# Four preactivated convolutions on eight images: another order of loads, staging slots and edge products, and fewer idle products

## The chip, the cores and the metric

The kernel runs on one core of one Trainium2 chip. The metric is device time in microseconds (us); lower is better. The time before is the median of three runs.

## The reference

The input is 8 images of 16 channels and 512x512 pixels, f32. Four layers follow each other, each of the form x + conv(group_norm(x)), with 8 groups of 2 channels over the whole image and no affine part:

```
x = x + conv3x3_reflect(gn(x), sum_e softmax(mean(gn(x)) @ fc_w.T + fc_b)_e * w_e) + bias   # layer 0, weights mixed for each image
x = x + conv3x3_circular(gn(x), w1)                                                       # layer 1
x = x + conv3x3_circular(gn(x), w2)                                                       # layer 2
x = x + conv5_diagonal_zero_padded(gn(x), w3)                                             # layer 3, 5 taps on a diagonal
```

So a layer can't start before the mean and variance of the whole image that the layer before made are known, and layer 0 needs them of the raw image. The norm is folded into the weights (scaled by 1/deviation) and into an offset, and the residual into the weights as an identity.

## The kernel before

**Tiles.** An image lies in SBUF as 16 units. A unit is one slot of the tensor `image` [128 partitions, 25 slots, 4, 518]: 4 rows of each of 8 strips, 16 channels; a partition holds 4 rows of 512 pixels with a margin. A whole image is about 16 MB, so it stays in SBUF for its four layers, and slots are reused by hand: slots 0 to 15 hold layers 1 to 3, raw units come into `RAW_SLOTS`, and the remaining slots hold rows shifted by half a unit (`RING_SLOTS`, `FIRST_SLOTS`), captured seams (`CAPTURE_SLOTS`) and, in the last layer, output on its way out (`STAGE_SLOTS`).

**Square layers (0, 1, 2).** For each unit TensorE (line 871, `square_half`) makes two halves of products 64x32 by 64x512 from the unit and from its shifted rows into a PSUM ring of four. ScalarE evicts each half into `image` with an offset (line 531), VectorE takes its statistics (lines 643, 644), and GpSimd copies the wrapped edge columns (351, 352). The shifted rows are DMA copies from SBUF to SBUF of 32 partitions each, half of them issued by SyncE (261, 263), half by GpSimd (412, 414), three units ahead (`next_rows`).

**Last layer.** `ORDER` goes 0, 15, 14, ... 1. GpSimd first corrects the columns beyond each unit's ends (`level_unit`, lines 360 to 366). TensorE makes two halves (n = 0 to 31) of products a turn from `image` itself (line 900), ScalarE writes them into a staging slot (542 to 547), and SyncE stores the slot (295). `STAGE_SLOTS` has three, taken in rotation: turn t waits for the store of turn t-3. After half 7 (`EDGE_AFTER`) the products of the first output column of every unit follow (`edge_columns`, line 917), which read all units of the image; ScalarE evicts them (559, 562).

**The next image.** Units 0 to 4 (`EARLY`) are loaded in layer 2 into slots that nothing holds then. The others (`ARRIVAL`) come in during the last layer, each once the unit that held its slot has been used, and all but the first of them after `edge_conv`, the end of the edge products. VectorE takes their statistics (626) and aggregates them (714); `head` makes the routing and the mixed weights out of them (714 to 797, 750), with three small products (996, 1001, 1006) and an exponential on ScalarE (603), which stands behind the last eviction of the last layer. Copies for the first three units of the next image (`first_rows`) are issued among the last stores.

**Idle products.** `keep_busy` (line 981) multiplies constants into an unused place: 4 products once the last but two halves of a layer are evicted, 8 after the product that spreads the moments, and 16 after the routing product. TensorE goes through its instructions in order, so the products of the next layer come behind them. Each such product shows as two records in the trace.

**Before the loop.** GpSimd issues 16 loads; SyncE issues the constants and then, as units are padded, the row copies of the first three units; GpSimd issues its half of these after five units.

## Time and profile before

| | |
|---|---|
| Time, median of 3 runs | 3165.12 us (3161.77 to 3170.12) |
| The profiled execution's own time | 3170.7 us |
| Its span, first to last instruction | 3168.6 us |
| Mean granted TensorE clock | 0.987 |
| TensorE products (PE) | 2956.3 us, 93% |
| VectorE | 1487.5 us, 47% |
| ScalarE | 1161.7 us, 37% |
| GpSimd | 687.7 us, 22% |
| DMA | 687.27 MB, mean 217 GB/s |

A share is the busy time over the span, an average over stages with different limits. An image takes about 389 us: some 85, 83 and 110 us for the square layers, and the rest for the last layer with the head of the next image.

### The profile page before, as it was taken

How to read it: one execution, taken by the hardware profiler on the slowest of the kernel's cores; microseconds unless marked ns; L12 is line 12 of the kernel's file. 1: busy time of each engine (PE TensorE's matmuls, PEld its weight loads, DVE VectorE, ACT ScalarE, POOL GpSimd, SP SyncE). 2: the span in 40 equal slices, each digit the busy share in tenths (PEclk: the TensorE clock that was granted, in tenths of full speed). 3: DMA queues.
4: the chain of work that ended last, by engine and by line, in shares of the span. 5: the costliest groups of instructions: out<-in, count | busy, mean ns of one | idle time of the engine just before them, and what ended most of it. 6: DMA issues, size and time to landing. Idle time of an engine off the chain costs nothing.

```text
span 3168.6 us, 123001 instructions
## 1 busy us (share of the span) xinstructions
PE 2956.3 (93%) x52302; PEld 1476.5 (47%) x52302; DVE 1487.5 (47%) x2696; ACT 1161.7 (37%) x1147; POOL 687.7 (22%) x2122
## 2 busy tenths in 40 slices
PE   0999979999899997999989999899998999899999
PEld 0355534554345543454435554345433455445545
DVE  5544445444455444554445544454534545445441
ACT  0443334433334233343333334333333433434334
POOL 2222212222122221221212222122122221222211
PEclk9999999999999999999999999999999999999999
DMA  8777588774977658777587775876768766787645
GB/s 269 208 191 190 164 335 214 191 198 163 334 201 207 194 189 311 194 204 208 189 313 188 186 227 223 279 189 178 224 237 271 188 185 201 286 249 188 172 121 215
DMA packets 115294, 687.27 MB, mean 217 GB/s; under 512 B 30976, under 2 KB 31616, under 8 KB 34048
## 3 DMA queue, kind: packets, MB, share of 16 engines
q0 software_dynamic: 56320, 339.54, 35.9%
q1 hardware_dynamic: 58368, 339.40, 35.1%
q8 instruction: 412, 6.75, 0.9%
q14 instruction: 194, 1.59, 0.1%
HBM read 136.95 MB, written 134.49 MB: 86 GB/s over the span
## 4 chain that ended last, share of the span: by engine, by line
PE 85%; DMA 9%; DVE 2%; issue 2%; ACT 1%; POOL 0%; SPq 0%; DVEq 0%; another core or an unknown queue 0%; ACTq 0%; POOLq 0%
PE psum L871 69%; PE psum L900 8%; DMA image<-x 6%; PE psum L981 6%; DMA out<-image 3%; ACT image L547 1%; DVE stats L656 1%; ACT image L523 1%; DVE raw_stats L626 0%; PE psum L917 0%; DVE agg L714 0%; PE psum L990 0%; DMA image<-image 0%; PE psum L962 0%; POOL image L449 0%
## 5 line engine op out<-in xcount | busy, mean ns | idle before, releaser
L871 PE MATMUL psum<-image,square_w 64*32 64x512 f32 x40960 | 2212.5, 589 | 1.0 <-DMA image<-image 1.0
L871 PEld LDWEIGHTS psum<-image,square_w 64*32 64x32 f32 x40960 | 1082.7, 106 | 1100.9 <-issue 1097.8
L531 ACT ACTIVATE image<-psum,square_offset 128x1024 f32<-128x1024 f32 x720 | 803.7, 1116 | 1452.9 <-PE psum L871 1296.6
L643 DVE BATCH_NORM_STATS2 stats<-image 128x6 f32<-128x512 f32 x720 | 499.4, 694 | 1009.2 <-ACT image L531 1003.0
L900 PE MATMUL psum<-image,diagonal_w 64*32 64x512 f32 x8192 | 473.6, 600 | 81.6 <-ACT image L547 79.0
L412 POOL DMA_DIRECT2D image<-image x360 | 178.5, 496 | 1521.4 <-PE psum L871 827.6
L644 DVE BATCH_NORM_STATS2 stats<-image 128x6 f32<-128x512 f32 x720 | 487.0, 676 | 0.0
L626 DVE BATCH_NORM_STATS2 raw_stats<-image 128x6 f32<-128x512 f32 x512 | 315.1, 679 | 327.9 <-DMA image<-x 314.4
L547 ACT ACTIVATE image<-psum,offset 128x1024 f32<-128x1024 f32 x232 | 250.9, 1112 | 357.1 <-PE psum L900 172.2
L900 PEld LDWEIGHTS psum<-image,diagonal_w 64*32 64x32 f32 x8192 | 175.5, 107 | 360.6 <-issue 208.3
L981 PE MATMUL psum<-expert_w,ones 128*128 128x288 f32 x832 | 235.1, 439 | 0.0
L981 PEld LDWEIGHTS psum<-expert_w,ones 128*128 128x128 f32 x832 | 166.2, 205 | 64.7 <-issue 19.3
L414 POOL DMA_DIRECT2D image<-image x360 | 177.2, 492 | 20.3 <-issue 18.1
L378 POOL DMA_DIRECT2D image<-x x112 | 61.5, 549 | 251.3 <-PE psum L900 149.1
L351 POOL COPY image<-image 128x4 f32<-128x4 f32 (+1 forms) x256 | 52.7, 206 | 244.0 <-ACT image L531 195.6
L373 POOL TENSOR_TENSOR root<-var_eps,minus_half 128x1 f32<-128x1 f32 x32 | 18.0, 561 | 332.3 <-DVE var_eps L734 240.8
L996 PE MATMUL psum<-agg,group_avg_sb 128*128 128x1 f32 x18 | 4.2, 304 | 79.7 <-DVE agg L714 79.6
L523 ACT ACTIVATE image<-psum,square_offset 128x512 f32<-128x512 f32 x48 | 33.0, 688 | 55.1 <-PE psum L871 55.1
L352 POOL COPY image<-image 128x4 f32<-128x4 f32 x256 | 50.5, 197 | 0.0
L342 POOL COPY image<-image 128x4 f32<-128x4 f32 x128 | 25.5, 199 | 88.0 <-DMA image<-x 87.8
L996 PEld LDWEIGHTS psum<-agg,group_avg_sb 128*128 128x128 f32 x18 | 3.5, 243 | 87.5 <-issue 66.9
L652 DVE BATCH_NORM_STATS2 stats<-psum 128x6 f32<-128x512 f32 x48 | 33.5, 699 | 18.9 <-PE psum L871 18.5
(90 smaller groups left out, 587.2 us busy)
## 6 DMA issues: line engine op xcount, KB each, us to landing
image<-image SPq DMA_DIRECT2D x752, 259.0 KB, 5.2
image<-image POOLq DMA_DIRECT2D x744, 259.0 KB, 5.2
image<-x POOLq DMA_DIRECT2D x128, 1036.0 KB, 11.9
out<-image SPq DMA_DIRECT2D x128, 1024.0 KB, 12.2
image<-image POOLq DMA_DIRECT2D x16, 194.2 KB, 4.2
image<-image SPq DMA_DIRECT2D x16, 194.2 KB, 5.7
image<-image POOLq DMA_DIRECT2D x32, 64.8 KB, 4.5
image<-image SPq DMA_DIRECT2D x16, 64.8 KB, 6.4
```

What stands on the lines that cost most here:

```text
L378: pool.dma_start(slot_run(native(0, u)), dram_unit(x, following, u)).then_inc(raw_in[u], DMA)
L412: pool.dma_start(rows_of(shifted(layer, u), SIDE, Q), rows_of(native(layer, u), SIDE + Q, Q)).then_inc(upper_in[ring_of(u)], DMA)
L414: pool.dma_start(rows_of(shifted(layer, u), SIDE + Q, Q), rows_of(native(layer, u + 1), SIDE, Q)).then_inc(upper_in[ring_of(u)], DMA)
L523: nc.scalar.activation(image[:, u, 2 * m, at:at + W], psum[:, n % 4, 0, :], ACT.Identity, bias=square_offset[:, :], scale=1.0).then_inc(fi ...
L531: nc.scalar.activation(image[:, u, 2 * m:2 * m + 2, at:at + W], psum[:, n % 4, :, :], ACT.Identity, bias=square_offset[:, :], scale=1.0).t ...
L547: nc.scalar.activation(stage_half(turn, 2 * m, 2), psum[:, n % TURNS, :, :].rearrange("p h w -> p (h w)"), ACT.Identity, bias=offset[:, 0: ...
L626: last = nc.vector.bn_stats(raw_stats[:, u, k, :], image[:, slot, k, PAD:PAD + W])
L643: nc.vector.bn_stats(stats[:, u, 2 * m, :], image[:, u, 2 * m, at:at + W])
L644: nc.vector.bn_stats(stats[:, u, 2 * m + 1, :], image[:, u, 2 * m + 1, at:at + W]).then_inc(stats_done, 1)
L871: last = nc.tensor.matmul(psum[Q * cg:Q * cg + Q, n % 4, h, :], *p[t], start=(t == 0), stop=(t == taps(layer) - 1), tile_position=(SIDE * ...
L900: last = nc.tensor.matmul(psum[Q * k:Q * k + Q, n % TURNS, h, :], diagonal_weights(from_h, block), image[SIDE * from_h:SIDE * from_h + SID ...
L981: nc.tensor.matmul(out, ones[:, :], expert_w[:, 0, :], start=True, stop=True, skip_group_check=True)
```

## The change

Seven edits in one.

- `IDLE_BEFORE`, `IDLE_BEHIND`, `IDLE_HEAD` go from 4, 8, 16 to 3, 5, 5.
- Before the loop, the row copies of the first three units are issued after the loads: SyncE waits until 15 units are padded, GpSimd issues its own after padding them. The order of units in `EARLY` is another.
- VectorE copies the columns that the edge products read into `edge_taps` (the memory of `stats`), once all units are corrected (`edge_kept`). The edge products read this copy and move from behind half 7 to behind half 21. GpSimd's loads wait for the copy instead of for the edge products.
- Unit 14's raw slot is 18 instead of 15; slot 15 becomes a staging slot. So two units (15 and 14) are loaded while the columns are corrected.
- Unit 5 is no longer loaded in the last layer. In layer 2 it is read ahead into slot 20 for its statistics alone (`peek_next`, `peek_statistics`), unit 0 is loaded over it later (`load_over_peek`), and unit 5 is loaded a second time into slot 6 at the start of layer 0 (`load_late`).
- There are four staging slots, and `TURN_STAGE` gives each turn's: slot 6 serves turn 12 alone, and a turn waits for the store of the last turn with the same slot (turn 2 for 0, turn 15 for 13, the others for the one three or four back).
- `flat_diagonal`, 14 small products for the offset, goes ahead of half 0.

Cut to its core (the register computations of the same waits on SyncE's side are left out):

```diff
 SLOTS = 25
-RAW_SLOTS = (20, 21, 22, 23, 24, *range(6, UNITS), 19)
-FIRST_SLOTS = (5, 4, 3, *(16, 17, 18) * 4)
+RAW_SLOTS = (20, 21, 22, 23, 24, *range(6, UNITS - 1), 18, 19)
+FIRST_SLOTS = (5, 4, 3, *(16, 17, 15) * 4)
 PAD = 4
...
 CAPTURE_SLOTS = (21, 22, 19)
-STAGE_SLOTS = (16, 17, 18)
+STAGE_SLOTS = (16, 17, 15, 6)
 STAGES = len(STAGE_SLOTS)
-EARLY = (0, 1, 2, 3, 4)
-EARLY_AT = (1, 3, 5, 7, 9)
-ARRIVAL = (15, 14, 13, 12, 11, 10, 9, 8, 7, 6, 5)
+TURN_STAGE = (0, 1, 0, 2, 1, 0, 2, 1, 0, 2, 1, 0, 3, 2, 1, 2)
+LATE = (5,)
+PEEKED = (5,)
+PEEK_SLOTS = (20,)
+PEEK_AT = ((2, 0),)
+EARLY = (4, 2, 3, 1, 0)
+EARLY_AT = (1, 3, 5, 8, 10)
+ARRIVAL = (15, 14, 13, 12, 11, 10, 9, 8, 7, 6)
 BUFS = 4
...
 DIAGONAL_COLS = 8 * Q
-EDGE_AFTER = 7
+EDGE_AFTER = 21
+EDGE_TAPS = 6
 EDGE_COLS = 4 * UNITS + len(SEAM_REPLACES)
...
 WHOLE, LAST_PART = 0, 1
-IDLE_BEFORE, IDLE_BEHIND, IDLE_HEAD = 4, 8, 16
+IDLE_BEFORE, IDLE_BEHIND, IDLE_HEAD = 3, 5, 5
 DIRECT = HALVES - 2
...
         def stage_rows(turn):
-            return slot_run(STAGE_SLOTS[turn % STAGES])[:, 0:K * W]
+            return slot_run(STAGE_SLOTS[TURN_STAGE[turn]])[:, 0:K * W]
+        def first_lower(img, u):
+            return img * (LAYERS * HALVES) - HALVES + (2 * ORDER.index(FIRST_SLOTS[u] - 1) + 2)
         def padded_level(img, layer, units):
-            return img * UNITS + (UNITS if layer == 0 and units > len(EARLY) else units)
+            if layer > 0:
+                return img * UNITS + units
+            return img * UNITS + (len(EARLY) if units <= len(EARLY) else UNITS)
...
             sp.dma_start(eye_dg[:, :], eye_diagonal).then_inc(wide_in, DMA)
+            sp.wait_ge(padded[0], UNITS - 1)
             for u in range(RING):
...
+            def peek_next(img, j):
+                following = nc.s_assert_within(img + 1, 1, N_IMG - 1, skip_runtime_bounds_check_because="only images before the last come here")
+                level = pool.to_reg(conv_level(img, 0, HALVES - 1))
+                pool.wait_ge(filled, 1)
+                pool.wait_ge(conv_done, level)
+                pool.dma_start(slot_run(PEEK_SLOTS[j]), dram_unit(x, following, PEEKED[j])).then_inc(peeked[j], DMA)
+            def load_over_peek(img, u, j):
+                level = pool.to_reg(raw_stats_level(img + 1, j + 1))
+                pool.wait_ge(filled, 1)
+                pool.wait_ge(raw_stats_done, level)
+                load_next(img, u)
+            def load_late(img, u):
+                b = STAGE_SLOTS.index(native(0, u))
+                level = pool.to_reg(img * (out_uses(b) * DMA))
+                pool.wait_ge(filled, 1)
+                pool.wait_ge(x_out[b], level)
+                pool.dma_start(slot_run(native(0, u)), dram_unit(x, img, u)).then_inc(raw_in[u], DMA)
             def load_after(img, u, layer, n):
...
             pool.wait_ge(filled, 1)
+            for u in (*EARLY, *ARRIVAL, *LATE):
+                pool.dma_start(slot_run(native(0, u)), dram_unit(x, 0, u)).then_inc(raw_in[u], DMA)
             for u in (*EARLY, *ARRIVAL):
-                pool.dma_start(slot_run(native(0, u)), dram_unit(x, 0, u)).then_inc(raw_in[u], DMA)
-            for u in EARLY:
                 reflect_raw(0, u)
...
                 next_rows(0, 0, u)
-            for u in ARRIVAL:
+            for u in LATE:
                 reflect_raw(0, u)
...
                         capture(img, 2)
+                    if layer == 0:
+                        with pool.If(img > 0):
+                            load_late(img, LATE[0])
                     for u in range(UNITS):
+                        if layer == 0 and u == 1:
+                            with pool.If(img > 0):
+                                reflect_raw(img, LATE[0])
                         if u + RING < UNITS - 1:
...
                                 capture(img, 1)
+                        if (layer, u) in PEEK_AT:
+                            with pool.If(img < N_IMG - 1):
+                                peek_next(img, PEEK_AT.index((layer, u)))
                         if layer == 2 and u in EARLY_AT:
+                            early = EARLY[EARLY_AT.index(u)]
                             with pool.If(img < N_IMG - 1):
-                                load_after(img, EARLY[EARLY_AT.index(u)], 1, HALVES - 1)
+                                if native(0, early) in PEEK_SLOTS:
+                                    load_over_peek(img, early, PEEK_SLOTS.index(native(0, early)))
+                                else:
+                                    load_after(img, early, 1, HALVES - 1)
                         if layer == 2 and u - 4 in EARLY_AT:
...
                     level_unit(img, n, u)
-                    if n == 2:
+                    if n in (2, 3):
                         with pool.If(img < N_IMG - 1):
-                            load_after(img, ARRIVAL[0], LAST - 1, HALVES - 1)
+                            load_after(img, ARRIVAL[n - 2], LAST - 1, HALVES - 1)
                 with pool.If(img < N_IMG - 1):
...
                     pool.wait_ge(filled, 1)
-                    pool.wait_ge(edge_conv, level)
-                    for i, u in enumerate(ARRIVAL[1:]):
+                    pool.wait_ge(edge_kept, level)
+                    for i, u in enumerate(ARRIVAL[2:]):
                         load_after(img, u, LAST, 2 * ORDER.index(native(0, u) - 1) + 1)
-                        if i >= 2:
-                            reflect_raw(img + 1, ARRIVAL[i - 2])
-                    for u in range(RING):
-                        first_rows(img + 1, u)
+                        if i >= 1:
+                            reflect_raw(img + 1, ARRIVAL[i - 1])
+                    first_rows(img + 1, 0)
+                    first_rows(img + 1, 1)
+                    first_rows(img + 1, 2)
                     for u in ARRIVAL[-3:]:
...
                     turn = n // 2
-                    if n % 2 == 0 and turn >= STAGES:
-                        level = act.to_reg(img * (out_uses(turn % STAGES) * DMA) + turn // STAGES * DMA)
+                    if n % 2 == 0:
+                        b = TURN_STAGE[turn]
+                        uses = TURN_STAGE[:turn].count(b)
+                        if uses > 0:
+                            level = act.to_reg(img * (out_uses(b) * DMA) + uses * DMA)
+                            act.wait_ge(filled, 1)
+                            act.wait_ge(x_out[b], level)
+                        else:
+                            with act.If(img > 0):
+                                level = act.to_reg(img * (out_uses(b) * DMA))
+                                act.wait_ge(filled, 1)
+                                act.wait_ge(x_out[b], level)
+                    if n == 2 * TURN_STAGE.index(2):
+                        level = act.to_reg(img + 1)
                         act.wait_ge(filled, 1)
-                        act.wait_ge(x_out[turn % STAGES], level)
-                    elif n % 2 == 0:
-                        with act.If(img > 0):
-                            level = act.to_reg(img * (out_uses(turn % STAGES) * DMA))
-                            act.wait_ge(filled, 1)
-                            act.wait_ge(x_out[turn % STAGES], level)
+                        act.wait_ge(edge_kept, level)
                     out_half(img, n)
...
                 raw_statistics(u, native(0, u))
+            def peek_statistics(img, j):
+                level = dve.to_reg(img * DMA + DMA)
+                dve.wait_ge(filled, 1)
+                dve.wait_ge(peeked[j], level)
+                raw_statistics(PEEKED[j], PEEK_SLOTS[j])
...
                         half_statistics(img, layer, n)
+                    if (layer, (n - 6) / 2) in PEEK_AT:
+                        with dve.If(img < N_IMG - 1):
+                            peek_statistics(img, PEEK_AT.index((layer, (n - 6) // 2)))
                     if layer == 2 and n - 6 in [2 * u for u in EARLY_AT]:
...
             nc.vector.memset(offset[:, :], 0.0).then_inc(out_done, 1)
-            for u in (*EARLY, *ARRIVAL):
+            for u in (*EARLY, *ARRIVAL, *LATE):
                 dve.wait_ge(raw_in[u], DMA)
...
                 move_diagonal(img, n)
+                level = dve.to_reg(img * UNITS + UNITS)
+                dve.wait_ge(filled, 1)
+                dve.wait_ge(padded[LAST], level)
+                nc.vector.tensor_copy(edge_taps[:, :, :, :], image[:, 0:UNITS, :, 0:EDGE_TAPS]).then_inc(edge_kept, 1)
                 with dve.If(img < N_IMG - 1):
...
                 return nc.tensor.matmul(psum[Q * k:Q * k + Q, 3, h, to:to + n], diagonal_weights(from_h, block),
-                                        image[SIDE * from_h:SIDE * from_h + SIDE, from_u:from_u + n, from_k, at:at + 1].rearrange("p u c -> p (u c)"),
+                                        edge_taps[SIDE * from_h:SIDE * from_h + SIDE, from_u:from_u + n, from_k, at:at + 1].rearrange("p u c -> p (u c)"),
                                         start=start, stop=True, tile_position=(SIDE * from_h, Q * k), skip_group_check=True)
...
                 pe.wait_ge(offset_done, img + 1)
-                pe.wait_ge(padded[LAST], img * UNITS + UNITS)
+                pe.wait_ge(edge_kept, img + 1)
                 inner = {(0, 0): (0, 15), (0, 1): (1, 14), (1, 0): (0, 15), (1, 1): (0, 14)}
...
                 pe.wait_ge(weights_done, layer_level(img, LAST))
+                flat_diagonal()
                 for n in range(HALVES):
                     diagonal_half(img, n)
-                    if n == 0:
-                        flat_diagonal()
                     if n == EDGE_AFTER:
```

## Rows read from the trace of the kernel before

**Rows 1.** The page's costliest groups: busy us, mean ns, idle before, releaser.

```profile
L871 PE MATMUL psum<-image,square_w 64*32 64x512 f32 x40960 | 2212.5, 589 | 1.0 <-DMA image<-image 1.0
```

**Rows 2.** Stretches: length, busy of PE, PEld, DVE, ACT, POOL, clock, DMA share, GB/s.

```profile
25.00:40.00 15.00, 0.00 (x0) 0.00 (x0) 5.05 (x10) 0.00 (x0) 0.32 (x2) 1.00 1.01 238
40.00:57.00 17.00, 0.00 (x0) 0.00 (x0) 16.86 (x28) 0.00 (x0) 2.21 (x14) 1.00 1.01 420
260.00:367.00 107.00, 107.00 (x2025) 56.03 (x2013) 54.40 (x90) 34.88 (x32) 16.63 (x40) 1.00 0.62 176
1545.00:1570.00 25.00, 21.74 (x524) 9.45 (x516) 3.07 (x7) 12.21 (x17) 9.39 (x40) 0.93 0.71 270
1570.00:1615.00 45.00, 36.32 (x656) 11.96 (x639) 22.88 (x38) 19.41 (x19) 8.83 (x29) 1.00 1.01 411
1622.00:1628.00 6.00, 5.59 (x13) 4.16 (x14) 1.66 (x8) 2.39 (x4) 0.00 (x0) 0.50 1.01 322
1629.00:1634.00 5.00, 5.00 (x51) 3.72 (x58) 0.69 (x3) 0.00 (x0) 0.00 (x0) 1.00 0.89 343
```

**Rows 3.** Order of time at the start of layer 2, image 0 (start, us, engine, line).

```profile
252.39 4.13 PE L981 MATMUL psum<-expert_w,ones 128*128 128x288 f32 x16
254.83 0.35 DVE L750 SCALAR_TENSOR_TENSOR square_w<-w_in,scale,eye_sq 128x128 f32<-128x128 f32 x1
256.45 3.67 PE L871 MATMUL psum<-image,square_w 64*32 64x512 f32 x64
```

**Rows 4.** Order of time in the last layer and head, image 3.

```profile
1552.75 0.27 POOL L366 TENSOR_TENSOR image<-kept,beyond 128x40 f32<-128x40 f32 x1
...
1558.50 1.70 PE L917 MATMUL psum<-image,diagonal_w 64*32 64x15 f32 x143
...
1563.30 0.27 PE L917 MATMUL psum<-image,diagonal_w 64*32 64x1 f32 x17 [3.10 <-issue]
...
1564.55 1.27 POOL L378 DMA_DIRECT2D image<-x  x2 [11.53 <-PE psum L917]
...
1622.86 10.74 PE L981 MATMUL psum<-expert_w,ones 128*128 128x288 f32 x32
...
1624.27 2.12 ACT L547 ACTIVATE image<-psum,offset 128x1024 f32<-128x1024 f32 x2 [6.52 <-DMA out<-image]
...
1629.48 0.42 DVE L750 SCALAR_TENSOR_TENSOR square_w<-mixed_w,scale,eye_sq 128x192 f32<-128x192 f32 x1
...
1633.53 0.37 PE L962 MATMUL psum<-raw_mean,square_w 64*32 64x1 f32 x24
```

**Rows 5.** Order of time before the first product.

```profile
39.91 19.82 DVE L626 BATCH_NORM_STATS2 raw_stats<-image 128x6 f32<-128x512 f32 x32 [5.58 <-DMA image<-x]
...
61.48 2.47 DVE L626 BATCH_NORM_STATS2 raw_stats<-image 128x6 f32<-128x512 f32 x4 [1.75 <-DMA image<-x]
...
74.19 0.50 PE L962 MATMUL psum<-raw_mean,square_w 64*32 64x1 f32 x24 [3.91 <-DVE square_w L750]
```

**Rows 6.** Order of time at the end of the kernel.

```profile
3162.26 0.42 DVE L750 SCALAR_TENSOR_TENSOR square_w<-mixed_w,scale,eye_sq 128x192 f32<-128x192 f32 x1
...
3167.42 0.37 PE L962 MATMUL psum<-raw_mean,square_w 64*32 64x1 f32 x24
```

**Rows 7.** Output store of turn 13, image 3, and its time to landing.

```profile
L295 SPq DMA_DIRECT2D out<-image x1: 348/348/348, 1612.7 to 1612.7; - x1
...
DMA to landing us min/median/max: 16.9/16.9/16.9
```

**Rows 8.** The seam of rows 4 in images 0 and 6.

```profile
452.21 2.12 ACT L547 ACTIVATE image<-psum,offset 128x1024 f32<-128x1024 f32 x2 [5.91 <-DMA out<-image]
...
466.09 0.37 PE L962 MATMUL psum<-raw_mean,square_w 64*32 64x1 f32 x24
...
2788.64 2.12 ACT L547 ACTIVATE image<-psum,offset 128x1024 f32<-128x1024 f32 x2 [6.19 <-DMA out<-image]
...
2797.89 0.37 PE L962 MATMUL psum<-raw_mean,square_w 64*32 64x1 f32 x24
```

23 lines of the change are left out of this document (13 added, 10 removed).

## Prediction

> **What bounds the kernel now.** I read the page's costliest groups first, then a table of stretches, then the order of instructions at each seam between stages. The group of the 3x3 products (line 871) is 2212.5 us busy in a span of 3168.6 and sat idle 1.0 us in all [rows 1]: inside the three square layers TensorE is the bound and waits for nobody, while the DMA engines are only 0.62 busy in layer 2 [rows 2]. So what the change adds there (one load read ahead in layer 2, its statistics, the late load before layer 0) has cover; what can move the time lies in the seams: before the first product, between two layers, and the last layer with the head of the next image.
>
> The last layer differs. From 1570 to 1615 the DMA engines are 1.01 busy at 411 GB/s while TensorE works 36.3 of 45 us [rows 2]: DMA is the bound there. But from 1545 to 1570 they are only 0.71 busy, 7.3 us unused out of 25 [rows 2]. The order of instructions says why: GpSimd finished the column corrections at 1552.75+0.27, and then waited for the edge columns of TensorE before it issued the next load at 1564.55; the last of those edge products started at 1563.30 after 3.10 us of issue gap [rows 4].
>
> The seams themselves end on products that compute nothing. Between layers the weights are ready at 254.83+0.35 = 255.18, the idle products run on, and the layer's first product starts at 256.45 [rows 3]. At the head of an image the weights are ready at 1629.48+0.42 = 1629.90, but the 16 idle products, begun at 1622.86, hold TensorE until 1633.53 [rows 4].
>
> **The change part by part.** The base is the profiled execution, 3170.7 us, of which 3168.6 is the span and 2.1 lies around it. It is 5.6 us above the median of the runs, 3165.1, and I take that off at the end.
>
> *Eight products behind the moments become five (three before them instead of four).* Eight take 4.13 us [rows 3], 0.52 each. Three fewer end 1.55 us sooner, at 254.97, which is 0.21 before the weights. So what is gained is the slack between weights and first product, not the whole 1.55: 256.45-255.18 = 1.27 for layer 2 [rows 3]; layers 1 and 3 repeat the pattern with 1.29 and 1.06, and so do the other seven images. Less about 0.05 each for the start, 3.5 us an image, times 8: **28 us**. Bounds: 0 and 3 x 1.55 x 8 = 37. The one fewer ahead of the moments is covered by the wait for the statistics: nothing.
>
> *Sixteen products at the head become five, at the end of the last image.* Weights at 3162.26+0.42 = 3162.68, flat products at 3167.42 [rows 6]. Five products end by 3161.5 even at half clock, so TensorE starts behind the weights: **4.7 us** (bounds 4 and 5).
>
> *First image: shifted rows behind the loads.* Before, SyncE puts six row copies among the loads. From 25 to 40 the DMA engines are full at only 238 GB/s, against 420 from 40 to 57 when loads run alone [rows 2]: 15 us moved two loads, which at 420 take 4.9, so the six copies cost 10 us of load time. VectorE waited for it, 5.58 us before 39.91 and 1.75 before 61.48, and ended its statistics at 61.48+2.47 = 63.95 [rows 5]. After the change the sixteen units come 2.5 us apart. VectorE needs 16 x 2.47 = 39.5 us from 13.2, its first start, on, so it cannot end before 52.7. The copies now start when fifteen units are padded, about 46.5 (the last unit's 61.5 less the 10 and two spacings), and share with the sixteenth load, which may cost it up to 3 us: end 52.7 to 55.5, gain 8.5 to 11.3, I take **10**. The twelve copies (1.1 to 1.7 us of DMA time each, by the same rows) then lie under the head, 10.3 us long from 63.95 to 74.19 [rows 5], and under the first two units; the order of unit loads costs nothing, as the statistics need them all. If the cover were gone, unit 0's four copies (some 7 us from 47) would still be in by 56, before TensorE's start at 64.
>
> *Last layer and head, seven times.* Here are the edge copy, the two early loads, the fewer loads and the other staging order.
> (a) Loads start sooner. The first two (units 15, 14) go out within the column corrections, since unit 14 now has slot 18, which no one stages in. The others wait for the copy of the edge taps: VectorE after 1553.0, half a microsecond (128 columns took 0.35 and 192 took 0.42 [rows 3, 4]; this is 384), instead of 1564.55. From then on each turn offers a load and a store, 4.9 us of DMA work in 3.4 of TensorE's, so the engines fill from about 1558. Of 7.3 us unused I expect 3.2 to remain: 4.1 back (0 to 7).
> (b) One load less in the stage: 2.5 us (1036 KB at 420 GB/s [rows 2]).
> (c) The staging order. Turn 12 has a stage slot of its own, and turns 13 and 14 wait for the stores of turns 9 and 10. But turn 15 waits for the store of turn 13, two turns back, where it waited for that of turn 12. ScalarE started turn 15 at 1624.27, 6.52 us after it could, on that store [rows 4]. One store more (2.4), one row copy (1.1) and a share of the late load (1.2), which GpSimd issues as soon as turn 12's store is in, now stand ahead of the deciding landing: 4.7 back.
> So the deciding store lands 4.1+2.5-4.7 = 1.9 us sooner.
> (d) What follows that landing. Before, from ScalarE's turn 15 to the flat products it was 1633.53-1624.27 = 9.3 us; in the other images 13.9 (the first) to 9.3 (the last), mean of seven 11.5 [rows 4, 8]. In the long ones the raw statistics came last; their load now leaves one turn sooner in a queue one load shorter, so they don't. With five idle products it is 1629.90+0.05-1624.27 = 5.7 everywhere. Gain 5.8.
> (e) The clock. Between 1622 and 1628 TensorE's granted clock was 0.50 [rows 2], that is 1.2 of 2.4 GHz, after it had waited for the head's small results; from 1629 it was 1.00 [rows 2], so it came back 5 to 6 us after the idle products began and under them. With five, and TensorE idle again until the weights, layer 0 pays: some 5.4 us at half rate, 2.7 us lost (0 to 3).
> The edge columns at half 21 instead of 7 take the same 5 us of TensorE (1558.50 to 1563.57 [rows 4]), now where it idles 1.25 us a turn and each queue holds 10 us of backlog; nothing, unless that backlog runs dry (rival below). The flat products ahead of half 0 move 0.5 us of TensorE and give the offset 2 us sooner: the first store leaves sooner, which turn 2, now waiting for store 0, uses up. VectorE's extra wait for the corrections holds back only unit 15's statistics, 3 us of work in a stage where it is half idle.
> Sum: 1.9+5.8-2.7 = 5.0, times 7: **35 us**. Bounds: nothing (a lost, c in full), and 9 an image (no clock loss, 1.3 more of a).
>
> *Layers 0 to 2.* One load and four statistics (2.5 us of VectorE) an image in layer 2, at 0.62 DMA [rows 2]; the late load must be in and padded before unit 4's rows, 10 us into layer 0, and is issued some 10 us ahead of it: nothing. Queued behind its wait on GpSimd are the rows of unit 4 on and the wrap of unit 0; a unit takes TensorE 5.2 us and three are ready, so it would have to be 10 us late to cost anything.
>
> Total 28+4.7+10+35 = 78. 3170.7-78 = 3093, less 5.6: **3088 us**.
>
> The Trainium skill ("TensorE: Matmul & The Clock Gate", section "Part 1: The HAM clock gate") speaks against such a cut: it says that TensorE sits at half clock by default and only sustained activity releases it. By that rule item (e) stands at its upper end, 3 us, and the sum would be 3090. The trace agrees so far: the clock was at half there and rose under the products.
>
> **Rivals.**
> *The stage gives nothing:* the deciding store lands no sooner or later, and the half clock eats what (d) gives. For it: turn 13's store, the one that now decides, took 16.9 us from 1612.7 to its landing at 1629.6 [rows 7], 5.5 later than turn 12's. Against: 7 us of unused DMA. 3165-43 = 3122.
> *The stage gives its full 9 an image:* no clock loss, should the clock come back under the five products, and little DMA time left unused. 3165-43-63 = 3059.
> *The clock falls between layers too:* the 0.2 us gaps of the three seams, with two waits around them, bring half clock into 24 layer starts, 2.7 us each, 65 us: 3088+65 = 3153. Against: from 1570 to 1615 the clock was 1.00 with TensorE 0.8 busy [rows 2].
> *Slower: the reuse two turns back.* Place: ScalarE's turn 15. If transfers start no sooner and store 13 lands at 1629.6 as now, layer 0 starts at 1629.6+5.7+2.7 = 1638.0 against 1633.5, 4.5 later, and the total is 3165-43+31 = 3153, still faster. It decides from 6.1 an image, when store 13 lands after 1631.2. The edge columns could do that: their 3.1 us issue gap arose with DMA half free, and at half 21 it is full; 5 us more in front of stores 11 to 13 with the queue run dry gives 3165-43+7x9.5 = 3188.
>
> **How the numbers follow.** Forecast (3072 to 3104) 0.50; stage nothing (3104 to 3140) 0.20; stage full (3050 to 3072) 0.16; clock between layers 0.04; the slower one 0.07; no change that can be told 0.03. The range to leave out about 2 in 10: 3060 to 3122. About 0.3% (9.5 us) is what a measurement of this kernel can tell from no change. Faster 0.90, same 0.03, slower 0.07.
>
> **What the profile after would show.** First product near 64 instead of 74. The first product of layers 1 to 3 within 0.1 us of their weights. In the last layer loads from about 1553 in this count, DMA share over 0.8 in its first 25 us, and the wait of ScalarE for an output store before turn 15 as the last long wait. Half clock in the first microseconds of layer 0. The forecast is wrong if that last wait is longer than 8 us after stores have been late, if the edge products' gap exceeds some 8 us, or if layer 0 to 2 show TensorE waiting for row copies.

## Result and the profile after

| | before | after |
|---|---|---|
| Time, median | 3167.12 us (3161.77 to 3170.12) | 3134.86 us (3124.30 to 3138.47) |
| The profiled execution and its span | 3170.7, 3168.6 us | 3135.3, 3133.2 us |
| Mean granted TensorE clock | 0.987 | 0.974 |

These are medians of four runs each. The ratio is 0.9894, interval 0.9867 to 0.9922: faster by 32 us, about 1%, where 78 were forecast. The time lies above the range that was forecast. The two spans differ by 35.4 us; all that follows is worked out from their traces.

A stage lasts from its layer's first product to that of the next, with the seam in it, so that these are longer than the 85, 83 and 110 us of products alone. "Landing" is when turn 12's or 13's store is in, counted from the start of the last layer; means over the seven images that have a next one.

| us | before | after |
|---|---|---|
| first product | 74.5 | 61.8 |
| layer 0, images 1 to 7 | 90.0 | 90.8 |
| layer 1 | 90.16 | 88.99 |
| layer 2 | 117.6 | 117.25 |
| last layer with the head | 91.1 | 88.9 |
| store 12, store 13 in | **79.1**, 84.9 | 74.2, **82.7** |
| last image, last layer to the end | 73.1 | 72.3 |

Bold is the store that turn 15 waits for. The sum: start 12.7, layer 1 8 x 1.17 = 9.4, layer 2 2.6, last layer 7 x 2.2 = 15.1, end 0.8; layer 0 takes 5.1 back.

The page's groups after (columns as in [rows 1]):

```profile
L944 PE MATMUL psum<-image,square_w 64*32 64x512 f32 x40960 | 2228.1, 592 | 5.3 <-issue 3.9
...
L685 DVE BATCH_NORM_STATS2 raw_stats<-image 128x6 f32<-128x512 f32 x512 | 313.8, 678 | 219.8 <-DMA image<-x 206.8
...
L599 ACT ACTIVATE image<-psum,offset 128x1024 f32<-128x1024 f32 x232 | 254.0, 1114 | 382.3 <-DMA out<-image 199.9
```

The 3x3 products are 15.6 us more busy than in [rows 1] for the same count (592 against 589 ns). Some 13 of these are the half clock at the start of layer 0, 1.9 us in each of seven images. They idle only 5.3 us, so nothing added to layers 0 to 2 holds them for long. ScalarE waits 199.9 us for output stores, 25 an image.

Before the first product, order of time (line 819 was 750, line 1035 was 962; to be read beside [rows 5]):

```profile
51.39 1.89 DVE L783 BATCH_NORM_AGGREGATE agg<-raw_stats 128x2 f32<-128x384 f32 x1
...
61.52 0.50 PE L1035 MATMUL psum<-raw_mean,square_w 64*32 64x1 f32 x24 [3.91 <-DVE square_w L819]
```

The statistics end at 51.4 instead of 63.95, and the flat products start at 61.52 instead of 74.19.

Start of layer 2, image 0, after, as [rows 3]:

```profile
238.97 2.67 PE L1054 MATMUL psum<-expert_w,ones 128*128 128x288 f32 x10
...
241.41 0.35 DVE L819 SCALAR_TENSOR_TENSOR square_w<-w_in,scale,eye_sq 128x128 f32<-128x128 f32 x1
241.86 0.66 PE L944 MATMUL psum<-image,square_w 64*32 64x512 f32 x8 [0.22 <-issue]
```

The weights are ready at 241.76 and the product starts 0.10 later, where 1.27 lay between them before.

The seam of [rows 4] after, TensorE:

```profile
1562.18 1.18 PE L990 MATMUL psum<-stats,diagonal_w 64*32 64x15 f32 x106
1567.00 0.93 PE L990 MATMUL psum<-stats,diagonal_w 64*32 64x14 f32 x54 [3.65 <-issue]
1567.78 19.68 PE L973 MATMUL psum<-image,diagonal_w 64*32 64x512 f32 x320
...
1591.15 2.67 PE L1054 MATMUL psum<-expert_w,ones 128*128 128x288 f32 x10
1605.05 0.49 PE L1035 MATMUL psum<-raw_mean,square_w 64*32 64x1 f32 x24 [11.22 <-DVE square_w L819]
```

and ScalarE:

```profile
1529.74 1.12 ACT L599 ACTIVATE image<-psum,offset 128x1024 f32<-128x1024 f32 x1 [3.31 <-DMA out<-image]
...
1580.71 1.11 ACT L599 ACTIVATE image<-psum,offset 128x1024 f32<-128x1024 f32 x1 [0.32 <-PE psum L973]
...
1584.14 1.12 ACT L599 ACTIVATE image<-psum,offset 128x1024 f32<-128x1024 f32 x1 [0.60 <-PE psum L973]
1599.37 2.12 ACT L599 ACTIVATE image<-psum,offset 128x1024 f32<-128x1024 f32 x2 [14.12 <-DMA out<-image]
1601.38 0.29 ACT L662 ACTIVATE expd<-logits,top 128x3 f32<-128x3 f32 x1
```

The line to see is the one with 14.12 us: all other turns of the layer are evicted by 1585.3, the logits have been ready since 1592.1, and both the last eviction and the exponential behind it wait for the store of turn 13. From the eviction's start to the flat products it is 1605.05-1599.37 = 5.68. Turn 2 (first row) now waits for store 0.

That store, issue and landing, then stretches of the changed kernel (columns as in [rows 2]):

```profile
L309 SPq DMA_DIRECT2D out<-image x1: 1982/1982/1982, 1583.8 to 1583.8; - x1
...
DMA to landing us min/median/max: 15.4/15.4/15.4
```

```profile
1517.00:1542.00 25.00, 24.04 (x459) 8.35 (x458) 5.67 (x12) 13.62 (x15) 12.28 (x51) 1.00 0.79 296
...
1565.00:1572.00 7.00, 4.88 (x94) 2.19 (x102) 3.86 (x7) 2.55 (x7) 0.00 (x0) 0.53 1.01 424
...
1589.90:1599.10 9.20, 2.92 (x12) 2.04 (x12) 1.14 (x6) 0.00 (x0) 0.59 (x1) 0.84 0.96 317
...
1605.00:1608.00 3.00, 2.95 (x56) 1.07 (x64) 0.32 (x2) 0.00 (x0) 0.00 (x0) 0.50 0.44 181
1608.00:1611.00 3.00, 3.00 (x49) 0.85 (x40) 0.00 (x0) 0.49 (x1) 0.00 (x0) 0.70 0.07 27
1611.00:1614.00 3.00, 3.00 (x64) 0.90 (x56) 1.29 (x2) 1.54 (x2) 0.00 (x0) 1.00 0.02 5
```

Between the landing of store 12 (1589.9) and that of store 13 (1599.2) the engines moved 9.2 us x 317 GB/s = 2.9 MB. A store is 1.0 MB, and six row copies of 259 KB, 1.6 MB, landed in between; the rest belongs to transfers that landed later. Over the seven images 3 to 7 copies landed there, 5.3 on the mean. The rows from 1605 on show the half clock at layer 0: 0.50 and then 0.70. The row from 1565 on, 0.53, shows it once more, behind the edge products.

### The profile page after: what moved, and what is told of

It reads as the page before. It is cut to its first block, busy times and chain, and to the rows that moved or that the text cites. A ratio compares the mean times of both kernels' runs of the same rounds, so it can differ in the third digit from the quotient of the medians.

```text
span 3133.2 us, 122354 instructions
## 1 busy us (share of the span) xinstructions
PE 2882.4 (92%) x51934; PEld 1394.8 (45%) x51934; DVE 1487.2 (47%) x2704; ACT 1162.8 (37%) x1147; POOL 688.3 (22%) x2129
## 3 DMA queue, kind: packets, MB, share of 16 engines
q1 hardware_dynamic: 58368, 339.40, 35.4%
## 4 chain that ended last, share of the span: by engine, by line
PE 82%; DMA 9%; issue 3%; DVE 2%; ACT 2%; SPq 1%; POOL 0%; DVEq 0%; ACTq 0%; POOLq 0%
PE psum L944 70%; PE psum L973 9%; DMA out<-image 8%; ACT image L599 2%; PE psum L1054 1%; DMA image<-x 1%; DMA image<-image 1%; DVE stats L722 1%; ACT image L575 1%; SPq L277 1%; PE psum L990 0%; PE psum L1063 0%; PE psum L1035 0%; POOL image L487 0%; SPq L275 0%
## 5 line engine op out<-in xcount | busy, mean ns | idle before, releaser
L599 ACT ACTIVATE image<-psum,offset 128x1024 f32<-128x1024 f32 x232 | 254.0, 1114 | 382.3 <-DMA out<-image 199.9
L1054 PE MATMUL psum<-expert_w,ones 128*128 128x288 f32 x464 | 140.9, 452 | 0.0
L1054 PEld LDWEIGHTS psum<-expert_w,ones 128*128 128x128 f32 x464 | 91.8, 208 | 42.8 <-issue 19.3
L575 ACT ACTIVATE image<-psum,square_offset 128x512 f32<-128x512 f32 x48 | 33.0, 688 | 55.1 <-PE psum L944 55.1
L367 POOL COPY image<-image 128x4 f32<-128x4 f32 x256 | 50.1, 196 | 0.0
L580 ACT ACTIVATE image<-psum,square_offset 128x512 f32<-128x512 f32 x48 | 33.0, 688 | 25.6 <-DVE stats L718 22.9
```

The source lines that it names most:

```text
L575: nc.scalar.activation(image[:, u, 2 * m, at:at + W], psum[:, n % 4, 0, :], ACT.Identity, bias=square_offset[:, :], scale=1.0).then_inc(fi ...
L599: nc.scalar.activation(stage_half(turn, 2 * m, 2), psum[:, n % TURNS, :, :].rearrange("p h w -> p (h w)"), ACT.Identity, bias=offset[:, 0: ...
L1054: nc.tensor.matmul(out, ones[:, :], expert_w[:, 0, :], start=True, stop=True, skip_group_check=True)
```

## The experiments

Ten kernels. Each ratio is to the kernel before as it ran beside them. Stages and landings of each, by the same reckoning:

| us | median | ratio to before | last layer | layer 0 | store 12, 13 in |
|---|---|---|---|---|---|
| idle products alone (on the kernel before) | 3118.6 | 0.9846 (0.9830 to 0.9863) | 86.0 | 89.9 | 78.6, 84.7 |
| the same and first copies behind the loads | 3105.4 | 0.9805 (0.9787 to 0.9822) | 86.0 | 89.7 | 79.1, 84.7 |
| the same and edge copy, edge products late | 3110.6 | 0.9815 (0.9792 to 0.9839) | 85.5 | 91.0 | 78.9, 85.3 |
| changed kernel, edges after half 7 | 3146.2 | 0.9937 (0.9920 to 0.9953) | 91.4 | 90.2 | 78.8, 85.2 |
| changed, turn 15 in slot 16 | 3116.7 | 0.9838 (0.9821 to 0.9854) | 80.4 | 96.6 | 74.0, 82.6 |
| changed, turn 13 in slot 16 | 3092.1 | 0.9755 (0.9731 to 0.9779) | 83.0 | 90.8 | 73.9, 81.6 |
| changed, stores first | 3116.2 | 0.9838 (0.9815 to 0.9861) | 85.0 | 91.2 | 70.9, 78.8 |
| turn 13 in slot 16, stores first | 3093.0 | 0.9762 (0.9740 to 0.9784) | 84.2 | 90.0 | 71.6, 79.6 |
| changed, 16 idle products at the head | 3126.5 | 0.9877 (0.9858 to 0.9897) | 88.0 | 89.8 | 74.3, 81.8 |
| turn 13 in slot 16, 9 at the head | 3096.2 | 0.9775 (0.9755 to 0.9794) | 84.1 | 89.1 | 73.3, 80.4 |

**The small parts by themselves.** First the kernel before with the new numbers of idle products:

```diff
-IDLE_BEFORE, IDLE_BEHIND, IDLE_HEAD = 4, 8, 16
+IDLE_BEFORE, IDLE_BEHIND, IDLE_HEAD = 3, 5, 5
```

> Kernel before with the fewer idle products alone (3, 5, 5 instead of 4, 8, 16), nothing else of the change. By the prediction's own terms: 28 us in the seams between layers, 4.7 at the end, and at each head what follows the last wait: 11.5 to 5.7, less some 2 for the half clock, but only partly where the raw statistics come last (three of seven images): 2 to 4 us an image, 14 to 28 in all. Theory A (the other edits gave a gain at the start and nothing in the last layer): 3167 - 50 = 3117 (3105 to 3125), so below the changed kernel, and the other edits together cost 5 to 30 us net of the 12.7 they gave at the start. Theory B (the other edits carried the stage, and the products at the head hid the clock): 3140 or more.

Measured: 3118.6 us (3115.8 to 3119.9), theory A. One line gives 48 us, more than the whole change. Its last layer is 5.0 shorter than before, with store 12 where it was.

Then, on top of it, the first image's row copies behind the loads:

```diff
             sp.dma_start(eye_dg[:, :], eye_diagonal).then_inc(wide_in, DMA)
+            sp.wait_ge(padded[0], UNITS - 1)
             for u in range(RING):
                 next_rows(0, 0, u)
...
-            for u in EARLY:
+            for u in (*EARLY, *ARRIVAL[:-1]):
                 reflect_raw(0, u)
             for u in range(RING):
                 next_rows(0, 0, u)
-            for u in ARRIVAL:
+            for u in ARRIVAL[-1:]:
                 reflect_raw(0, u)
```

> Kernel before with the fewer idle products and with the first image's row copies behind its loads, nothing else. The start gave 12.7 us in the trace of the changed kernel (first product 61.8 instead of 74.5). Theory A (the parts add): 3118.6 - 12 = 3106 (3101 to 3112), some 28 us under the changed kernel, which is then what the last-layer edits cost in all. Theory B (the start gains less without the other order of units or gives it back in layer 0): 3112 to 3120.

Measured: 3105.4 us (3104.0 to 3109.2), theory A, first product at 61.6. So these two parts give 62 us, and the rest of the change costs 29. By the stages the last layer takes 2.9 us more an image than here, 20 in seven, layer 0 takes 1.1 more, 8 in seven, and the end of the kernel 2.5.

**The edge products.** On that kernel, the edge copy with the later edge products:

```diff
-EDGE_AFTER = 7
+EDGE_AFTER = 21
+EDGE_TAPS = 6
...
-                    pool.wait_ge(edge_conv, level)
+                    pool.wait_ge(edge_kept, level)
...
-                                        image[SIDE * from_h:SIDE * from_h + SIDE, from_u:from_u + n, from_k, at:at + 1].rearrange("p u c -> p (u c)"),
+                                        edge_taps[SIDE * from_h:SIDE * from_h + SIDE, from_u:from_u + n, from_k, at:at + 1].rearrange("p u c -> p (u c)"),
```

> As the one with fewer idle products and the later row copies, and also the edge copy: edge products read it and stand behind half 21, GpSimd's loads wait for the copy; three staging slots in rotation, no read ahead, no late load, unit 14 in slot 15 as before. Theory A (the copy lets loads go sooner and turn 15 still waits for turn 12's store, so 2 to 4 us an image are gained, less 2 at the end): 3106 - 20 = 3086 (3078 to 3098). Theory B (edge products at half 21 stall TensorE for 5 us just where stores 11 and 12 should go, and eat the gain): 3100 to 3115.

Measured: 3110.6 us (3103.7 to 3116.3), in theory B's range. Unused DMA time in the layer's first 25 us fell from 7.4 to 5.7, so the loads did go out sooner, but store 12 landed at 78.9 instead of 79.1. The last layer itself is 0.6 us shorter, so theory B's reason is not borne out in full: the 5 us lie in the end of the kernel, 4.0 longer, and in layer 0, 1.3 longer on the mean and 95.2 in one image. What made that one long was not tried.

And the changed kernel with its edge products early again:

```diff
-EDGE_AFTER = 21
+EDGE_AFTER = 7
```

> Changed kernel with the edge products back behind half 7, still read from the copy. Theory A (at half 21 they stall ScalarE and with it the stores of turns 11 to 13, since the queue runs nearly dry there): the store of turn 13 lands 1 to 4 us sooner in the stage; at the end of the kernel 2 us: 3135 - 7*2.5 - 2 = 3115 (3105 to 3128). Theory B (their place costs nothing, the backlog covers it): loads start later by the 5 us of TensorE at half 7, total 3133 to 3150.

Measured: 3146.2 us (3144.6 to 3148.5), theory B's range: at half 7 they cost 11 us more than at half 21. Store 12 lands 4.6 later and store 13 2.5 later. The end of the kernel is 3.0 shorter (69.25 from the last layer on).

**The deciding wait.** The changed kernel with turn 15 in a slot whose store is long in:

```diff
-TURN_STAGE = (0, 1, 0, 2, 1, 0, 2, 1, 0, 2, 1, 0, 3, 2, 1, 2)
+TURN_STAGE = (0, 1, 0, 2, 1, 0, 2, 1, 0, 2, 1, 0, 3, 2, 1, 0)
```

> Changed kernel with one number changed: turn 15 stages in slot 16, whose last store (turn 11) is four turns back, instead of slot 15, whose last store is that of turn 13. Theory A (the wait for store 13 sets the head): in the changed kernel ScalarE was ready for turn 15 some 14 us before that store landed (1599.16 in image 3). Without the wait its last halves, the exponential and the weights move ahead until the chain of the raw statistics bounds them: top is ready at 1592.1, weights 3.6 us later at 1595.7, layer 0 at 1596 instead of 1605.4. 9 us in image 3, some 6 to 9 in each, 7 images: 3135 - 55 = 3080 (3065 to 3095), and the stretch from the first product of the last layer to that of layer 0 falls from 88.9 to 80 to 83 us. Theory B (the stage is bound by the sum of the DMA work, whoever waits for it): layer 0 then waits for row copies instead; total 3130 to 3140, and TensorE shows waits for copies in the first units of layer 0.

Measured: 3116.7 us (3113.2 to 3118.3), in neither range. The last layer fell from 88.9 to 80.4, so the wait for store 13 was worth 8.5 us an image. But layer 0 grew from 90.8 to 96.6: slot 16 is also where the shifted rows of unit 3 go, and they now wait for the very last store. So theory A had the last layer right and theory B the waits in layer 0. The page's group and a row of TensorE show it:

```profile
L944 PE MATMUL psum<-image,square_w 64*32 64x512 f32 x40960 | 2229.3, 592 | 45.6 <-DMA image<-image 39.3
```

```profile
1610.43 5.89 PE L944 MATMUL psum<-image,square_w 64*32 64x512 f32 x80 [3.96 <-DMA image<-image]
```

So the wait is moved, and 39.3 us of it come back here. Turn 13 in that slot leaves turn 15 free and gives the slot back two stores sooner:

```diff
-TURN_STAGE = (0, 1, 0, 2, 1, 0, 2, 1, 0, 2, 1, 0, 3, 2, 1, 2)
+TURN_STAGE = (0, 1, 0, 2, 1, 0, 2, 1, 0, 2, 1, 0, 3, 0, 1, 2)
```

> Changed kernel with one number changed: turn 13 stages in slot 16 (last store that of turn 11) instead of slot 15, so turn 15, still in slot 15, waits for the store of turn 9 and not of turn 13. Turn 15 in slot 16 had cut the last layer to 80.4 us but made the rows of unit 3, which go to slot 16, wait for the last store: layer 0 grew to 96 us. Theory A' (both are the same thing, a last store read by someone too early): here unit 3's slot is freed by turn 13's store and unit 5's by turn 15's, so the last layer is 81 to 83 us and layer 0 stays at 90 to 91 us: 3135 - 7*7 = 3086 (3078 to 3098). Theory B' (the DMA work itself bounds the seam, wherever the wait stands): layer 0 grows to 94 us or more by waits for row copies, or the last layer stays over 86: 3110 or more.

Measured: 3092.1 us (3086.3 to 3098.4), theory A', 43 us under the changed kernel and 2.4% under the one before. The last layer is 83.0. ScalarE, image 3:

```profile
1562.00 3.12 ACT L599 ACTIVATE image<-psum,offset 128x1024 f32<-128x1024 f32 x3 [4.42 <-DMA out<-image]
...
1568.72 1.11 ACT L599 ACTIVATE image<-psum,offset 128x1024 f32<-128x1024 f32 x1 [0.60 <-PE psum L973]
1573.48 0.30 ACT L662 ACTIVATE expd<-logits,top 128x3 f32<-128x3 f32 x1 [3.65 <-DVE top L854]
```

The wait of 4.42 is now at turn 13, and the last evictions and the exponential wait for TensorE and VectorE. Of the 43 us the last layer gives 5.9 in each of seven images, 41.

**Why store 13 is late.** SyncE issues the row copies of turns 12 to 14 ahead of the store of the same turn. The next kernel moves nothing but that order:

```diff
                 for turn in range(UNITS):
+                    store(img, turn)
                     if 12 <= turn < 12 + RING:
                         with sp.If(img < N_IMG - 1):
                             first_rows(img + 1, turn - 12)
-                    store(img, turn)
```

> The changed kernel with SyncE's row copies for the next image one place later: each pair goes out behind the store of its turn instead of ahead of it (turns 12, 13, 14), so two fewer copies stand ahead of the store of turn 13, the deciding one; all else is the same, the amount moved too. Theory A (what keeps turn 13's store 8.5 us behind turn 12's is the row copies that share the DMA engines with it, five or so at 1.1 to 1.4 us): two copies fewer bring its landing 2 to 3 us forward, that much in each of seven last layers, 14 to 20 us in all, if the copies that go later are still in before the layer's first unit needs them: about 3117. Rival B (the engines serve both queues and all that is queued side by side, so that the order within one queue moves no landing): within 5 us of the changed kernel, 3130 to 3137.

Measured: 3116.2 us (3111.2 to 3118.2), theory A, 19 us under the changed kernel. Store 13 is in 3.9 us sooner, and the last layer is 3.9 shorter. On the mean of the seven images 1.5 of the 3.9 lie ahead of its issue, which comes at 66.3 instead of 67.8 from the start of the layer, and 2.4 between issue and landing, 12.5 instead of 14.9. Store 12 comes forward too, by 3.3. Its ScalarE wait and that store, to be read beside the 14.12 and 15.4 above:

```profile
1589.17 2.12 ACT L599 ACTIVATE image<-psum,offset 128x1024 f32<-128x1024 f32 x2 [9.81 <-DMA out<-image]
```

```profile
L309 SPq DMA_DIRECT2D out<-image x1: 1657/1657/1657, 1576.8 to 1576.8; - x1
...
DMA to landing us min/median/max: 12.1/12.1/12.1
```

The same order where nothing waits for store 13:

> The version with turn 13 in slot 16 (3092 us earlier, last layer 83.0 on the mean), with SyncE's row copies for the next image behind the store of their turn. There ScalarE's turn 13 waits for the store of turn 11, ahead of which no such copy stands, and turn 15 waits for nothing. Theory A: nothing to gain in the last layer, and the rows of the first unit come one store (2.4 us) later, still under the head: 3087 to 3097. Rival B (the copies are the last to arrive at layer 0 already): layer 0 starts or stalls up to 2.4 us later an image, 3092 to 3109.

Measured: 3093.0 us (3088.2 to 3097.9): nothing gained, as theory A has it. Store 13 is in sooner here too (79.6 against 81.6), by 2.0 where it was 3.9 in the other pair of kernels, but no wait hangs on it.

**The clock.** The changed kernel with the old 16 products at the head, and the version with turn 13 in slot 16 with 9:

```diff
-IDLE_BEFORE, IDLE_BEHIND, IDLE_HEAD = 3, 5, 5
+IDLE_BEFORE, IDLE_BEHIND, IDLE_HEAD = 3, 5, 16
```

> Changed kernel with 16 idle products at the head again, 5 elsewhere. Layer 0 began at half clock for 3 to 5 us in each of seven images. Theory A: the head now waits some 12 us for ScalarE, so 16 products (8 to 11 us from 1591) end before the weights at 1605 and cost nothing; they bring the clock up, and layer 0 gets 1.9 us shorter in each image; at the end of the kernel they cost 4 to 5 us. 3135 - 13 + 5 = 3127 (3120 to 3133). Theory B (the loss in layer 0 is of another kind: row copies that come late behind the late load): layer 0 as long as in the changed kernel, total 3138 to 3142.

> As the one with turn 13 in slot 16, and 9 idle products at the head instead of 5. Theory A' (the head now waits for its own small results alone, 5 us from the routing product to the weights): 5 products at half clock, 1 us each, end with the weights; 9 end 2 to 4 us behind them, and save 1 to 2 us of half clock in layer 0: 0 to +2 us an image, 3 to 4 at the end: 10 us (3 to 18) slower than with 5. Theory B' (ScalarE still waits for stores there): 5 to 12 us faster than with 5.

Measured: 3126.5 us (3121.0 to 3131.5) and 3096.2 (3092.8 to 3099.9), in the ranges of theories A and A'. In both traces layer 0 gets shorter, by 1.0 and 1.7 us an image. In the first that costs nothing, since TensorE has 11.22 us to wait there anyway in image 3; its time is under the changed kernel's, but the two intervals of the ratio overlap. By the granted clock the 16 products bring back 0.8 of the 1.9 us. In the second the last layer gets 1.1 longer, and the times can't be told apart. There most of the 1.7 is not the clock: with five products that kernel lost only 0.35 us an image to it in layer 0. The rest is mostly waits for row copies, which made one layer 0 of the seven 96.3 us long. The head of image 3 with five idle products, that long layer 0 behind it, and the clock of its first stretch:

```profile
1572.45 5.15 PE L1054 MATMUL psum<-expert_w,ones 128*128 128x288 f32 x10
1577.53 0.43 PE L1035 MATMUL psum<-raw_mean,square_w 64*32 64x1 f32 x24
...
1598.40 1.96 PE L944 MATMUL psum<-image,square_w 64*32 64x512 f32 x16 [4.89 <-DMA image<-image]
```

```profile
1577.50:1580.50 3.00, 3.00 (x81) 1.50 (x88) 0.32 (x2) 0.00 (x0) 0.00 (x0) 0.96 0.82 290
```

TensorE doesn't idle ahead of the layer, and the granted clock is 0.96 where the changed kernel has 0.50 and 0.70.

## Why the prediction was wrong

*The deciding wait was named, its size was not.* What failed is step (c), what the staging order costs, priced at 4.7 us. Its parts were one store (2.4), one row copy (1.1) and a share of the late load (1.2). Store 13 landed 8.5 behind store 12. The share of the late load is next to nothing: GpSimd issued it at 1597.21, 2 us before that landing, and 0.3 to 2.7 us before it in the seven images. The copies are not one but 5.3 on the mean. As an estimate from the prediction's own prices, 2.4 for the store and 5.3 times 1.1 for the copies make 8.2. A copy ahead also holds SyncE itself. In image 3 turn 13 is evicted at 1580.71+1.11 = 1581.82, and its store goes out at 1583.79, as SyncE issues a row copy until 1583.48. From that eviction to the issue it is 0.2 us on the mean before, 2.4 after and 1.0 with stores first. Moving each pair of copies behind its store brought the landing 3.9 us forward in one pair of kernels and 2.0 in another. And taking turn 15's wait away, by turn 13 in slot 16, gave 3092 us. That this is 4 from the forecast doesn't make the other terms right. The prediction had a warning in its own rows: store 13 was 5.5 behind store 12 in the kernel before [rows 7], and this stood with a rival instead of in the sum. On the mean it is 5.8, but already the 5.5 are 0.8 more than 4.7. That alone is 0.8 x 7 = 6 us. The whole of (c) is 3.8 short, 27 us in seven images. Of the other 3.0 an image the landings of image 3 say this much: stores 12 and 13 went out 5 us apart in both kernels, but six copies landed between the two stores after and three before. Why the copies fall there was not tried by itself.

*(a) the sooner loads.* 4.1 were forecast, 1.9 came back in the first 25 us (7.5 to 5.6 unused). What kept the rest unused was not tried; turn 2 now waits for store 0 [the first row of ScalarE after]. (a) and (b) should have brought store 12 forward by 6.6; it came 4.9 sooner. The kernel with the edge copy alone shows (a) without the rest: 1.7 less unused, and a landing 0.2 sooner. The changed kernel with the edge products at half 7 has the load less and the staging slots, and its store 12 is in at 78.8, 0.3 sooner than before. So neither half of the change moves the landing alone, and both together bring 4.9; the terms (a) and (b) do not add as they were added. They fell 1.7 short together, 12 us in seven images.

*The edge products* were put at nothing in the stage, and that does not hold. In image 3 they take 5.8 us with their gap, from 1562.18 on, and the granted clock from 1565 to 1572 is 0.53, some 3 us lost. ScalarE's turns 11 to 14 wait for TensorE then and for no store. What that adds to the landing is not shown: with the edge products at half 7 store 13 goes out 1.1 sooner on the mean and lands 2.5 later.

With (a), (b) and (c) together the deciding landing came at 82.7, 3.6 later than before's 79.1, where the forecast had 1.9 sooner. That is 5.5 us in each of seven images, 39 of the 43 us that are missing between the two profiled executions.

*(d) what follows the landing* held, 5.8 as forecast: 91.1-79.1 = 12.0 before, 88.9-82.7 = 6.2 after. It holds over the table: in the six kernels with five idle products where turn 15 waits (for store 12 in the first three, for store 13 in the changed kernel, with its edges early and with stores first), the next layer starts 6.2 to 7.4 us behind the deciding landing.

*(e) the clock* came near in size, by luck. TensorE idled 11.22 us ahead of the layer in image 3; the granted clock was 0.50 from 1605 to 1608, 0.70 from there to 1611. That is 3 x 0.5 + 3 x 0.3 = 2.4 us lost in image 3 and 1.9 on the mean, 2.7 forecast. But the forecast laid it to the five idle products, in a head without the long wait. The kernels that have just that lost far less in layer 0: 0.25 us an image with the idle products alone, 0.54 with the first copies behind the loads, 0.35 with turn 13 in slot 16. TensorE idled 0.3 to 1.2 us there on the mean, and 9.4 in the changed kernel. So most of the half clock is a price of the wait for store 13, of the same step (c), and not of the fewer products by themselves.

The Trainium skill ("TensorE: Matmul & The Clock Gate", section "Part 1: The HAM clock gate") has TensorE at half clock unless it is kept busy. By that rule the head should show it after 11 us of idling, and the trace agrees, 0.50 for the first 3 us; the kernels that hardly idle there, and hardly lose, bear on it too.

*The moments.* 3.5 an image were forecast. Layer 1 gave 1.17, where 1.22 was forecast. Layer 2 took 117.0 in five images, 0.6 less, and holds 0.5 of flat products that came later before: 1.1 for the moments, where 1.0 was forecast. In the other three it lost 0.2 to 1.4 to pauses. Layer 0's share can't be told from the clock.

*First image.* 12.7 instead of 10. From 25 to 40 the engines moved loads alone, 423 GB/s instead of the 238 of [rows 2], and VectorE went through all its statistics without a wait, 12.8 to 51.4: 38.6 us where 39.5 was counted. What the forecast allowed for the sixteenth load beside the copies, up to 3 us, wasn't due.

*End of the kernel.* 4.7 were forecast, 0.8 came. The part that was priced held: from the weights to the flat products it is 0.4 us instead of 4.7. But the layer's last product ended 3.5 later from its start. The edge products at half 21 were costed at nothing. In the last image no loads compete, nothing hides them, they hold an issue gap, and the clock falls behind them:

```profile
3099.46 1.67 PE L990 MATMUL psum<-stats,diagonal_w 64*32 64x15 f32 x134
3103.66 0.31 PE L990 MATMUL psum<-stats,diagonal_w 64*32 64x1 f32 x26 [2.53 <-issue]
...
3122.81 2.12 ACT L599 ACTIVATE image<-psum,offset 128x1024 f32<-128x1024 f32 x2 [1.99 <-DMA out<-image]
```

```profile
3106.00:3109.50 3.50, 3.50 (x53) 1.53 (x45) 0.00 (x0) 1.21 (x2) 0.00 (x0) 0.68 0.06 12
```

They take 4.5 us from first to last, where before's took 2.3 at half 7. With them at half 7 the tail is 3.0 shorter. But it is not the place alone: with turn 13 in slot 16 and 9 idle products they stand at half 21 too, take 2.2 us without the long gap, the clock stays up, and the tail is 69.2, as short as with half 7.

*The rivals.* "The stage gives nothing" (3122) came nearest, with its reason: turn 13's store decides, and it is late. The slower rival named the same place; its price of 6.1 an image wasn't reached, as store 13 was not late enough and five idle products gave 5.8 back. Layers 0 to 2 lost next to nothing to row copies (1.4 of the 5.3 us idle at most), and no clock fell between layers. One sign of being wrong that the forecast had named did come: the last wait for an output store, 14.12 us, is longer than 8.

## What to carry to other kernels

When a reuse moves to another transfer, list everything that is issued on both queues between the old and the new deciding transfer, copies inside the memory too, and price the landing by that; how far the new one lands behind the old one in the profile before belongs in the sum (5.8 us here, where the sum had 4.7 and 8.5 came). A staging slot has a second user more often than it seems: freeing one wait here put 39 us in front of the rows of unit 3, and one number of the slot table (turn 13 instead of 15) made the difference between 3117 and 3092. Try the one-line part of a change alone first; here it gave more than the whole. And a loss of clock belongs to the idle time ahead of it, so price the wait first and the clock from it.

## What the runs showed that was not expected

The order inside one queue moves landings even when both queues share the engines: two 259 KB copies behind a store instead of ahead of it brought it 3.9 us forward in one pair of kernels and 2.0 in the other, 1.0 to 1.9 each, against 1.1 to 1.7 of DMA time by the first image's rows. The Trainium skill ("DMA: Bandwidth & Descriptors", section "Queues, rings and completion order") says that an engine takes turns between the queues it has work for and goes through each one in order. The runs agree in that what stands ahead in the store's own queue delays it by about its own time, and the copies that landed between stores 12 and 13 came from both queues, three of SyncE's and three of GpSimd's in image 3.

SyncE's issue itself gets long late in the stage, with several transfers not yet in. Its rows in image 3 after:

```profile
1577.39 0.55 SPq L275 DMA_DIRECT2D image<-image  x1
...
1581.39 2.09 SPq L277 DMA_DIRECT2D image<-image  x1
1583.79 1.98 SPq L309 DMA_DIRECT2D out<-image  x1
1586.17 3.49 SPq L275 DMA_DIRECT2D image<-image  x1
1589.71 3.64 SPq L277 DMA_DIRECT2D image<-image  x1
1593.66 2.10 SPq L309 DMA_DIRECT2D out<-image  x1
```

A copy takes 0.55 us to issue at 1577 and 3.5 to 3.6 from 1586 on, so the store of turn 14 behind it, evicted at 1585.3, goes out only at 1593.66. That the number of transfers under way is the reason is not shown.

The 160 small edge products are followed or broken by a gap in which TensorE waits for nothing that the profile shows. In the changed kernel it stands within them in five of eight images:

```profile
792.62 1.75 PE L990 MATMUL psum<-stats,diagonal_w 64*32 64x15 f32 x156
799.18 0.27 PE L990 MATMUL psum<-stats,diagonal_w 64*32 64x1 f32 x4 [4.81 <-issue]
```

It is 4.81, 2.96, 3.65, 5.00 and 2.53 us in images 1, 2, 3, 6 and 7 (the eight are 0 to 7). In images 0, 4 and 5 the edge products run through in 1.8 us, and a gap of 2.3 to 3.0 comes some 5 us behind them, among the large products. The five other kernels with half 21 and five idle products at the head have it in the same images at much the same size; with 9 or 16 there the set of images is another. At half 7 before it was 2.1 to 3.1 in three images and under 1 in the others. So it hangs on the image and on the program, with loads beside it or without. What makes it stays open.
